# Image and tap loads of phase A moved from SyncE's queue to ScalarE's

### What is the reference?

```python
p = jnp.pad(x, ((0, 0), (0, 0), (1, 1), (1, 1)))
s = jnp.concatenate([p[:, :, 2:, 1:-1], p[:, :, :-2, 1:-1], p[:, :, 1:-1, 2:],
                     p[:, :, 1:-1, :-2], p[:, :, 1:-1, 1:-1]], axis=1)      # 5 * C channels
y = _conv(s, w1, b1, 1, 0, C5) + _conv(s, w2, b2, 8, 8, C5) + _conv(s, w3, b3, 12, 12, C5)  # depthwise
return _conv(y, w4, b4, 1, 0, 1) + shortcut                                 # 1x1, 640 -> 128
...
# layer 1: 1x1 conv, 3x3 depthwise, SiLU, two Mamba scans, batch norm, gate
```

### What was edited?

The function that issues a channel's loads moves from SyncE's program to ScalarE's, word for word but for the engine. ScalarE issues the loads of the first two channels ahead of its first split, and the loads of c + 2 between its split of c + 1 and its eviction of c. They go into a hardware queue of their own. SyncE keeps the stores of phase A and all transfers behind it.

```diff
@@ SyncE's program
-            def load_channel(ch):
-
-                sp.wait_ge(xh_done, ch.back(2).count())
-                sp.sem_inc(passed, 1)
-                sp.wait_ge(xl_done, ch.back(2).count())
-                sp.sem_inc(passed, 1)
-                for r in range(RES):
-                    sp.dma_start(xa[ch.slot][r * MB:(r + 1) * MB], x_c[ch.c, r]).then_inc(xa_loaded[ch.slot], 16)
-                sp.wait_ge(th_done, ch.back(2).count())
-                sp.sem_inc(passed, 1)
-                sp.wait_ge(tl_done, ch.back(2).count())
-                sp.sem_inc(passed, 1)
-                sp.dma_start(traw[ch.slot], a["traw"][ch.c]).then_inc(ta_loaded[ch.slot], 16)
-
...
-            for k in range(2):
-                load_channel(Chan(0, k))
             with sp.Fori(0, C // 2 - 1) as v:
                 for k in range(2):
-                    load_channel(Chan(v, k + 2))
                     store_channel(Chan(v, k))
@@ ScalarE's program
+            def load_channel(ch):
+
+                act.wait_ge(xh_done, ch.back(2).count())
+                act.sem_inc(passed, 1)
+                act.wait_ge(xl_done, ch.back(2).count())
+                act.sem_inc(passed, 1)
+                for r in range(RES):
+                    act.dma_start(xa[ch.slot][r * MB:(r + 1) * MB], x_c[ch.c, r]).then_inc(xa_loaded[ch.slot], 16)
+                act.wait_ge(th_done, ch.back(2).count())
+                act.sem_inc(passed, 1)
+                act.wait_ge(tl_done, ch.back(2).count())
+                act.sem_inc(passed, 1)
+                act.dma_start(traw[ch.slot], a["traw"][ch.c]).then_inc(ta_loaded[ch.slot], 16)
+
+            for k in range(2):
+                load_channel(Chan(0, k))
             split(Chan(0, 0))
             with act.Fori(0, C // 2 - 1) as v:
                 for k in range(2):
                     split(Chan(v, k + 1))
+                    load_channel(Chan(v, k + 2))
                     evict(Chan(v, k))
```

### Where does the old version spend its time?

How to read it: one execution, slowest core, us unless ns; L and a number is a source line. 1 busy time by engine, 2 the same in 40 slices (tenths; PEclk the granted TensorE clock), 3 DMA queues, 4 the chain that set the end, 5 groups by cost and what they waited for, 6 DMA issues and landing times.

```text
span 7895.4 us, 200075 instructions
## 1 busy us (share of the span) xinstructions
PE 6597.3 (84%) x67204; PEld 3706.8 (47%) x67204; DVE 5250.8 (67%) x9564; ACT 3521.1 (45%) x5250; POOL 3186.4 (40%) x4127
## 2 busy tenths in 40 slices
PE   6777777777676997997998999899799799799766
PEld 3333333333233664664664565566466466466322
DVE  3333333333265997997898799699699699677533
ACT  2333323333233554554554455455455455344355
POOL 0000000000002774775675676577477477466100
PEclk8888888888898998998998999899899899899888
DMA  7888888888864453543454454344354345455699
GB/s 193 226 224 227 226 227 227 227 227 226 226 218 136 153 159 107 156 153 121 144 156 128 136 158 141 123 153 156 107 158 155 111 154 159 125 156 159 256 426 410
DMA packets 854350, 1447.45 MB, mean 183 GB/s; under 512 B 89764, under 2 KB 504068, under 8 KB 811908
## 3 DMA queue, kind: packets, MB, share of 16 engines
q1 hardware_dynamic: 854020, 1443.68, 61.2%
HBM read 885.54 MB, written 557.85 MB: 183 GB/s over the span
## 4 chain that ended last, share of the span: by engine, by line
PE 27%; DVE 19%; issue 15%; DMA 7%; DVEq 2%; SPq 1%; ACT 1%; POOL 1%; POOLq 0%; ACTq 0%
DVE arena L980 6%; DMA result<-arena 3%; PE bank L1311 3%; PE bank L1304 3%; DVE arena L1066 3%; PE bank L1381 3%; DVE arena L1051 2%; PE bank L1366 2%; PE bank L1359 2%; PE bank L1329 2%; DMA arena<-in_x 1%; DMA arena<-y_spill 1%; DVE arena L1072 1%; PE bank L1266 1%; DVE arena L1044 1%
## 5 line engine op out<-in xcount | busy, mean ns | idle before, releaser
L980 DVE SCALAR_TENSOR_TENSOR arena<-arena,dww 128x512 f32<-128x512 f32 x1792 | 1675.1, 985 | 101.5 <-ACT arena L778 101.5
L1212 PE MATMUL bank<-arena 32*128 32x512 f16 x15360 | 1055.9, 430 | 574.7 <-DVE arena L926 553.7
L1212 PEld LDWEIGHTS bank<-arena 32*128 32x128 f16 x15360 | 426.1, 103 | 1197.9 <-issue 916.4
L641 POOL MEMSET arena<- 128x780 f32 x2 | 1.5, 747 | 2150.2 <-SPq L493 2150.2
L786 ACT ACTIVATE arena<-arena,dwb 128x512 f32<-128x512 f32 x256 | 184.9, 722 | 1311.7 <-DVE arena L985 1311.7
L926 DVE TENSOR_SCALAR arena<-bank 128x512 f32<-128x512 f32 x512 | 329.1, 684 | 641.4 <-PE bank L1212 641.4
L685 POOL TENSOR_TENSOR arena<-arena 128x512 f32<-128x512 f32 x256 | 403.1, 1575 | 727.0 <-DVE arena L1078 727.0
L679 POOL TENSOR_TENSOR arena<-mask_le_h,par_hf 128x512 f16<-128x512 f16 x512 | 685.8, 1358 | 4.3 <-POOL arena L670 3.7
L745 ACT ACTIVATE arena<-bank 128x512 f32<-128x512 f32 x512 | 275.3, 589 | 826.4 <-PE bank L1212 826.4
L1066 DVE SCALAR_TENSOR_TENSOR arena<-arena,bank 64x64 f32<-64x64 f32 x2048 | 569.9, 278 | 75.0 <-PE bank L1350 14.7
L911 DVE TENSOR_TENSOR arena<-arena 128x160 f32<-128x160 f32 x256 | 83.2, 325 | 779.9 <-DMA arena<-in_traw 775.5
(11 more groups left out here) (200 smaller groups left out, 13088.3 us busy)
## 6 DMA issues: line engine op xcount, KB each, us to landing
stack_spill<-arena SPq DMA_DIRECT2D x256, 1024.0 KB, 8.9
arena<-stack_spill SPq DMA_DIRECT2D x257, 512.0 KB, 4.1
arena<-s_spill SPq DMA_DIRECT2D x512, 256.0 KB
arena<-stack_spill SPq DMA_DIRECT2D x514, 192.0 KB, 2.6
arena<-y_spill SPq DMA_DIRECT2D x72, 1024.0 KB, 9.7
arena<-in_traw SPq DMA_DIRECT2D x128, 560.0 KB, 5.2
arena<-center_spill SPq DMA_DIRECT2D x257, 256.0 KB, 4.2
arena<-in_x SPq DMA_DIRECT2D x257, 256.0 KB, 4.7
```

What stands on the lines that cost most here:

```text
L980: dve.scalar_tensor_tensor(rows(acc_odd) if j == 7 else sum_j, block_source(u, j), dww[:, j:j + 1], sum_j, ALU.mult, ALU.add).then_inc(dw_ ...
L1212: ins = mm(bank[r][:], tw[g, j * TG:j * TG + 4 * MB], xx[g, bs, XB + COFF[j]:XB + COFF[j] + W], start=n == 0, stop=n == len(work) - 1)
```

### What were the times without the change?

| | before |
|---|---|
| median of 3 runs (lowest to highest) | 7877.06 us (7872.54 to 7891.14) |
| profiled execution: its time, its span | 7897.5 us, 7895.4 us |
| mean granted TensorE clock, share of full speed | 0.914 |
| busy share of the span: PE, DVE, ACT, POOL | 84%, 67%, 45%, 40% |
| from 400 to 2000 us, busy per 400 us: PE | 288 to 298 us |
| the same, DVE | 131 to 133 us |
| the same, ACT | 122 to 123 us |
| the same, granted TensorE clock | 0.86 to 0.88 |
| the same, share of the DMA engines busy | 0.89 |
| the same, moved by DMA | 225 to 227 GB/s |

### Faster or slower?

New time over old: 1.0307, so slower.

The kernel became slower: 8128.51 us median (8084.93 to 8145.92) against 7880.11 us (7872.54 to 7891.14). The ratio is 1.0307, 95% interval 1.0270 to 1.0344.

The account below looks back on a forecast made before the run. The prediction took one queue's transfers to bound the kernel where the change acts: 16.5 us a channel falls to 15.4 us, 1.1 us x 127 = 140 us, and 7877 - 140 = 7737 us, 8 times in 10 between 7630 and 7890.

Parts of the forecast that it names:

- The queue bounds phase A, and the loads stand badly behind the stores: Phase A: one queue's transfers bound it, engines 89.1% busy; center stores hold SyncE's issue 6.87 us ahead of the loads.
- 140 us on early loads: Channel loop: the expected gain, 1.1 us x 127, from 16.5 to 15.4 us a channel.
- The change makes the loads early: Channel loads: ScalarE can issue them at 1228.57, about 3.2 us before SyncE at 1231.76, sharing engines with the stores.
- The issue on ScalarE takes about 2.3 us and mostly falls into time it idles: Between ScalarE's split and eviction: added issue of about 2.3 us with taps, mostly falling into ScalarE's idle time.
- the sign: Whole kernel: faster by over 0.3% at chance 0.76, within 0.3% 0.10, slower 0.14.
- a stall of 4.43 us: ScalarE's issue: stalling as SyncE's did, it would hold the eviction and most of the gain would go; no own chance.
- A floor of 14.7 us a channel, and the engines become 95% busy: Phase A transfers: floor 16.5 us x 0.891, saving at most 1.8 us; 95% busy gives 15.4 us a channel.
- Slower only if two queues cost the engines more per packet: DMA engines: small image packets interleaved with stores cut the rate 5%, 108 us more, 7985 us; slower had chance 0.14.
- the rival named for the slow side: DMA engines: two queues' interleaved packets cost more each, 0.85 us x 127, ending at 7985 us; slower had chance 0.14.

### Why was the prediction wrong?

The forecast was a gain of 140 us, to 7737 us; the kernel lost 248 us. The main cause of the 3.1% is that ScalarE's own instruction stream is held while it issues the loads, right in front of the eviction for which TensorE waits. In every second channel of the changed kernel the five issues kept ScalarE 9.2 us and TensorE waited 13.0 us, of which the last 8.0 us were for ScalarE alone. That is 4.0 us a channel; 2.2 us more waiting a channel are left, so the taps, waited for in half of the channels only, gave back about 1.8 us. With nothing altered but the place of these issues, behind the eviction of the first half, the kernel took 7907 us in place of 8129; with the issues given to the idle GpSimd at the same point in the order, 7909 us. A second queue need not cost time: with GpSimd issuing the loads early into its software queue, the kernel took 7702 us. For a second hardware queue with early loads no run shows the cost.

Step by step:

- The queue bounds phase A, and the loads stand badly behind the stores: right. With SyncE alone and only its loads moved one channel ahead, the kernel took 7744 us, 143 us less. The prediction had set 140 us on early loads. That the two agree is in part luck: it took the transfers' cost as fixed at 14.7 us of engine time a channel and the share as rising to 0.95 (which would give 15.5 us a channel, not the 15.4 it used), and in that run the cost fell to 13.8 us and the share stayed at 0.90.
- The change makes the loads early: this failed. It takes them out from behind the stores of channel c, but puts them behind ScalarE's split of channel c + 1, which itself waits for the loads of c + 1. So the loads form a closed loop of issue, landing, split and next issue. Landing was slower, too, as the stores were served at the same time: the taps took 8.8 us at the median, 5.2 us before. The prediction compared two moments of the old timeline (1228.57 against 1231.76) and did not run the loop on for a second turn. The price of this step: with GpSimd as issuer, 7909 us when it waits for that split and 7702 us when it does not.
- The issue on ScalarE takes about 2.3 us and mostly falls into time it idles: this failed, and by it the sign. It was sized by four image issues of 1.85 us at the start of the kernel, where no stores were in flight. The issues took 2.5 us in one channel and 10.5 us in the next, where SyncE's center stores were being issued and moved. The warning was in the trace of before: SyncE's own issues of the same four loads took 4.43 us behind stores. The prediction named a stall of 4.43 us as a risk that would hold the eviction and take most of the gain, but the stall was twice that, stood in front of TensorE's second half, and turned the gain into a loss.
- A floor of 14.7 us a channel, and the engines become 95% busy: the floor was not passed in any run (15.0 us in the fastest, by 3.73 MB at 248 GB/s), but the reasoning by share failed. In the faster runs the share stayed at about 0.90 while the rate rose from 226 to 243 and 248 GB/s; with ScalarE's issue behind the first half it rose to 0.97 at 225 GB/s.
- Slower only if two queues cost the engines more per packet: the rival named for the slow side was not the one that came. The changed kernel's engines were busy for 79% of phase A, 14.6 us a channel against 14.7 us, so the packets did not cost more. They did where ScalarE issued behind the first half: 0.97 of 16.6 us, 16.1 us a channel, in a kernel that took 7907 us.

The Trainium skill, page "Perfetto Trace Analysis", section "DMA Instruction — HWDGE (DVE, Sync)", says that the descriptor generator is locked for exclusive use while one sequencer's transfer is set up, and that the profiled interval of an issue holds the wait for this lock. Here the wait for another sequencer can be at most half of the hold. An image issue took 0.32 to 0.35 us at the start of the stores, and about 2.2 us while SyncE's center stores were being issued. But of the 9.6 us in which the five issues ran, 4.8 us lie behind SyncE's last issue, and in the kernel before, the four image issues took 4.43 us behind stores with SyncE as the only issuer. So behind a backlog of transfers an issue is slow even while no other engine issues; in what part of the chip it is then held up, no run here shows. The page "DMA: Bandwidth & Descriptors" of the Trainium skill, section "Issuing engines are not separate DMA queues", says that all issuers share the same 16 engines and that issuing from several saves only the sequencer's time for it, which it calls usually small relative to the transfer. In the hold read from the timeline it was not small: 2.2 to 2.8 us for each of three image loads, where an image load lands 8.6 us after its issue at the median, and 10.5 us for the five; on the engine whose time it took, it decided.

### What carries over to other kernels?

A transfer's issue occupies the instruction stream of its engine, and behind another queue's backlog it can take several times what it takes alone (2.2 us and more against 0.35 us here); so issue from an engine that nobody waits for, or put the issue behind the work that others wait for. When a load is moved, write down which event releases it and whether that event itself waits for the previous load: if it does, one load at a time is in flight, however many buffers and queues there are. Before adding a queue, try the order within the one there is: issuing the loads one channel earlier gave 1.8% here, where the second queue as first placed lost 3.1%.

### What was unexpected of the hardware?

- An empty queue did not protect its issuer. ScalarE's earlier loads had all landed (the taps by 1226.2) when it issued four image loads in 7.97 us. Only the first took 0.32 us; the fourth still took 2.75 us, most of it after SyncE had stopped issuing.
- Issues of SyncE beside it did not slow ScalarE when the DMA engines had been empty just before (share 0.00 from 1207 to 1211 us): from 1211 to 1213 us SyncE issued its edge and stack stores, and ScalarE's image issues between them took 0.34 to 0.35 us.
- GpSimd's issue kept its pace beside the same stores: 0.58 us at the median for an image load, 0.79 us at most, over 512 loads in the 7702 us run. Its queue is a software one in the profile, with packets of 3.3 KB on average. Its loads took long to land (11.3 us for images, 14.4 us for taps), which did not matter once they were early.
- The busy share of the DMA engines says little of what they can still give: 0.97 at 225 GB/s (loads in ScalarE's hardware queue, behind its first half's eviction) and 0.90 at 243 GB/s (one queue, loads one channel ahead) were both measured with the same transfers, at 2.0 KB a packet.
